# One ctx visit a step, upper NF4 comparisons on ScalarE, and probabilities stored query-major

**Trace summary.** The page is one execution under the profiler, slowest core; times in us unless marked ns, Lnnn a source line. Parts: engine busy times, 40 slices in busy tenths (PEclk is TensorE's granted clock), DMA queues, the critical chain, the costliest instruction groups (busy, mean ns, idle before and its releaser), DMA issues.

```text
span 1568.6 us, 29882 instructions
## 1 busy us (share of the span) xinstructions
PE 1527.9 (97%) x7572; PEld 1080.9 (69%) x7572; DVE 1230.7 (78%) x3031; ACT 876.1 (56%) x1950; POOL 489.9 (31%) x598
## 2 busy tenths in 40 slices
PE   6989999999999999999999999999979999999997
PEld 5866666666666666666666666666648888888886
DVE  6989999999999999999999999999974552444413
ACT  4556676666666766666667666666633432222211
POOL 0244444444444444444444444444410000000000
PEclk9989999999999999999999999999989999999998
DMA  8732322223223223232232222322423301010000
GB/s 283 244 118 67 93 64 78 82 64 84 75 67 92 64 73 87 64 84 75 67 93 64 79 81 64 87 73 68 116 77 82 81 21 41 0 53 0 27 1 27
DMA packets 110226, 119.91 MB, mean 76 GB/s; under 512 B 36977, under 2 KB 80113, under 8 KB 110193
## 3 DMA queue, kind: packets, MB, share of 16 engines
q1 hardware_dynamic: 109904, 118.71, 26.5%
q10 hardware_dynamic: 288, 0.79, 0.1%
HBM read 97.36 MB, written 22.02 MB: 76 GB/s over the span
## 4 chain that ended last, share of the span: by engine, by line
PE 92%; DVE 5%; DMA 1%; ACT 1%; SPq 1%; issue 1%; DVEq 0%; ACTq 0%
PE banks L392 17%; PE banks L495 15%; PE banks L394 15%; PE banks L393 15%; PE banks L481 15%; PE banks L504 3%; PE banks L470 2%; PE banks L474 2%; PE banks L473 2%; PE banks L472 2%; PE banks L471 2%; PE banks L526 1%; PE banks L516 1%; DMA x_all<-x_dram 1%; DMA m_rows<-m_st 1%
## 5 line engine op out<-in xcount | busy, mean ns | idle before, releaser
L893 POOL TENSOR_TENSOR w_neg<-below,w_neg 128x256 f32<-128x256 f32 x396 | 351.2, 887 | 327.0 <-DVE below L968 321.7
L797 ACT ACTIVATE prob<-banks,negmax 128x512 f32<-128x512 f32 x512 | 355.6, 694 | 172.9 <-DVE negmax L1208 169.5
L778 ACT ACTIVATE prob_t<-banks 128x512 f32<-128x512 f32 x512 | 307.3, 601 | 165.0 <-PE banks L481 150.7
L1208 DVE TENSOR_REDUCE negmax<-banks 128x1 f32<-128x512 f32 x512 | 348.2, 680 | 8.5 <-PE banks L394 3.3
L481 PEld LDWEIGHTS banks<-ident,prob 128*128 128x128 f32 x2048 | 249.7, 140 | 112.5 <-issue 52.9
L481 PE MATMUL banks<-ident,prob 128*128 128x128 f32 x2048 | 310.4, 274 | 1.4 <-ACT prob_t L778 1.4
L495 PE MATMUL banks<-prob_t,c_now 128*64 128x512 f32 x1024 | 247.7, 605 | 0.0
L392 PE MATMUL banks<-kv_lo,qe_hi 128*128 (+1 forms) x512 | 243.5, 476 | 4.0 <-DVE qe_lo L926 4.0
L394 PE MATMUL banks<-kv_hi,qe_hi 128*128 (+1 forms) x512 | 202.3, 395 | 0.0
L393 PE MATMUL banks<-kv_hi,qe_lo 128*128 (+1 forms) x512 | 201.3, 393 | 0.0
L972 DVE TENSOR_TENSOR w_pos<-w_pos,above 128x256 f32<-128x256 f32 x462 | 191.2, 414 | 2.3
(11 more groups left out here) (123 smaller groups left out, 2204.1 us busy)
## 6 DMA issues: line engine op xcount, KB each, us to landing
m_now<-m_rows SPq DMA_DIRECT2D x64, 512.0 KB, 3.3
inv_sum<-inv_row SPq DMA_DIRECT2D x128, 128.0 KB, 3.0
w_in<-w_ffn_dram SPq DMA_DIRECT2D x66, 128.0 KB, 2.7
dq<-w_out SPq DMA_DIRECT2D x66, 128.0 KB, 2.6
m_rows<-m_st SPq DMA_DIRECT2D x16, 512.0 KB, 3.9
c_now<-c_rows SPq DMA_DIRECT2D x64, 128.0 KB, 2.5
dq_in<-dq SPq DMA_DIRECT2D x22, 256.0 KB, 2.8
wn_in<-wq_nope_dram SPq DMA_DIRECT2D x16, 256.0 KB, 3.8
```

Of the source, the lines that this page charges most:

```text
L778: act.activation(m["prob_t"][:, u, s, :, t * P:(t + 1) * P], bank(4 + tau % 2).rearrange("p (j q) -> p j q", j=TB), ACT.Copy).then_inc(pro ...
L797: act.activation(m["prob"][:, tau, :], bank(tau % 4), ACT.Exp, bias=m["negmax"][:, tau:tau + 1], accum_out=m["rowsum"][:, u, tau:tau + 1]) ...
L893: pool.tensor_tensor(m["w_neg"][:, :], m["below"][:, i, :], m["minus1"][:, :] if i == 0 else m["w_neg"][:, :], ALU.add).then_inc(pool_step, 1)
L1208: dve.tensor_reduce(m["negmax"][:, tau:tau + 1], bank(tau % 4), AX_X, ALU.max, negate=True).then_inc(max_done, 1)
```

**Timings so far.**

| What | Value |
|---|---|
| Median of 3 runs | 1572.94 us |
| The profiled execution: its time, its span | 1571.51 us, 1568.6 us |
| PE / DVE / ACT / POOL busy over the span | 97% / 78% / 56% / 31% |
| Granted TensorE clock over the span | 0.991 |
| Chain that ended last | PE 92%, DVE 5% |
| L481 PE, transposes of the probabilities | 2048 records, 310.4 us |
| L495 PE, ctx product (two records a matmul) | 1024 records, 247.7 us |
| L504 PE, values product, from 600 to 800 us | 24 records, 12.3 us |
| L778 ACT, evacuation to `prob_t` | 512 x 601 ns |
| L797 ACT, exponentials | 512 x 694 ns |
| L972 DVE, sum of the upper levels, 256 columns | 462 x 414 ns |

**Reference program.**

```python
q = ((ln(x) @ Wq_c.T + bq_c) @ Wq_up.T + bq_up)             # 32 heads x (128 + 64)
kv = ln(x) @ Wkv_c.T + bkv_c                                # 64 latent + 64 rope, shared
k_nope, v = split(kv[..., :64] @ Wkv_up.T + bkv_up)         # per head, 128 + 128
attn = softmax(q @ k.T / sqrt(192))                         # 4 x 32 x 512 x 512
out = einsum('bhsv,Hv->bsH', attn @ v, Wo) + bo             # the heads are summed
x = x + ln(out)

# each of w1, w2 (1376 x 512), w3 (512 x 1376), in blocks of 64:
absmax = max(abs(block)); normalized = block / absmax
idx = searchsorted(bounds, normalized)                      # 15 bounds, 16 codes
w = NF4_CODE[idx] * absmax
h = silu(ln(x) @ dq1.T) * (ln(x) @ dq2.T)
x = x + ln(h @ dq3.T)
```

**Patch.** It does three things. (1) The four key tiles of `attend` run together in round 6 of the next step. (2) Upper comparisons 1 to 7 leave VectorE: ScalarE computes `Relu(2^60 * (w_n - bound))` into a ring of four tiles (`over`), and VectorE takes the minimum with the step height and adds it to the sum in one instruction; the levels sit in other rounds. (3) `prob_t` holds the queries with the tile index fastest (`q * 4 + t`), so ScalarE writes every fourth element; `ctx`, `inv_sum` and `osum` then have that order too, `normalise` reads and writes contiguously, and `sum_of_heads` puts the order right once a sequence. Some prelude tiles move, and the second chunk begins earlier in the prelude.

```diff
@@ TensorE, step
-                    if tau == 1 and not (isinstance(n, int) and n < 2):
-                        attend(n - 2, u, 2)
-                        attend(n - 2, u, 3)
                     if not (first and tau < 4):
                         transposes(k - 4, (tau + 4) % 8)
                     if tau == 6 and not first:
-                        attend(n - 1, 1 - u, 0)
-                        attend(n - 1, 1 - u, 1)
+                        for j in range(TB):
+                            attend(n - 1, 1 - u, j)
@@ ScalarE
+            def over(n, i):
+                act.wait_ge(scaled, 4 * n + 4)
+                if i > YS:
+                    act.wait_ge(added, POS * n + i - YS + 1)
+                act.activation(m["over"][:, i % YS, :], m["w_n"][:, :], ACT.Relu, scale=FAR,
+                               bias=m["bounds"][:, i:i + 1]).then_inc(over_done, 1)
@@ evacuate
-                act.activation(m["prob_t"][:, u, s, :, t * P:(t + 1) * P],
+                act.activation(m["prob_t"][:, u, s, :, :].rearrange("p j (q t) -> p j q t", t=TB)[:, :, :, t],
                                bank(4 + tau % 2).rearrange("p (j q) -> p j q", j=TB), ACT.Copy).then_inc(probt_done, 1)
@@ sum_of_heads
-                act.activation(m["o_now"][:, :], m["osum"][:, bass.ds(b * S, S)], ACT.Identity,
+                act.activation(m["o_now"][:, :].rearrange("p (t q) -> p t q", t=TB),
+                               m["osum"][:, bass.ds(b * S, S)].rearrange("p (q t) -> p t q", t=TB), ACT.Identity,
                                bias=m["bv_sum"][:, 0:1]).then_inc(o_now_done, 1)
@@ ScalarE, step
+            OVERS_AT = {2: (1,), 3: (2,), 5: (3, 4), 6: (5, 6), 7: (7,)}
+                    for i in OVERS_AT.get(tau, ()):
+                        over(n + LEAD, i)
@@ VectorE, level
-                to = m["w_pos"][:, u, :] if i == 0 else m["above"][:, i % 2, :]
...
-                dve.tensor_scalar(to, m["w_n"][:, :], BOUNDS[NEG + i], STEPS[NEG + i],
-                                  ALU.is_gt, ALU.mult).then_inc(above_done, 1)
+                if i == 0:
+                    dve.tensor_scalar(m["w_pos"][:, u, :], m["w_n"][:, :], BOUNDS[NEG], STEPS[NEG],
+                                      ALU.is_gt, ALU.mult).then_inc(added, 1)
...
                 if i >= 1:
-                    dve.wait_ge(above_done, (2 * POS - 2) * n + 2 * i)
-                    dve.tensor_tensor(m["w_pos"][:, u, :], m["w_pos"][:, u, :], m["above"][:, i % 2, :],
-                                      ALU.add).then_inc(above_done if i < POS - 1 else pos_done, 1)
+                    dve.wait_ge(over_done, (POS - 1) * n + i)
+                    dve.wait_ge(added, POS * n + i)
+                    dve.scalar_tensor_tensor(out=m["w_pos"][:, u, :], in0=m["over"][:, i % YS, :], scalar=STEPS[NEG + i],
+                                             in1=m["w_pos"][:, u, :], op0=ALU.min, op1=ALU.add).then_inc(added, 1)
@@ normalise
-                dve.tensor_tensor(m["ctx"][:, u, :].rearrange("p (t q) -> p t q", t=TB),
-                                  bank(7).rearrange("p (t q) -> p t q", t=TB),
-                                  m["inv_sum"][:, u, :].rearrange("p (q t) -> p t q", t=TB), ALU.mult).then_inc(ctx_done, 1)
+                dve.tensor_tensor(m["ctx"][:, u, :], bank(7), m["inv_sum"][:, u, :], ALU.mult).then_inc(ctx_done, 1)
@@ VectorE, step
-            LEVELS_AT = {1: (0,), 3: (1, 2), 4: (3,), 5: (4, 5), 6: (6,), 7: (7,)}
+            LEVELS_AT = {3: (0, 1), 4: (2,), 6: (3, 4, 5, 6), 7: (7,)}
```

More of the change, by code:

```diff
@@ L73 @@
 KEPT_AT = 90784
+YS = 4
+FAR = 2.0 ** 60
 def after(engine, semaphore, value):
@@ L98, in layout @@
         ("m_st", [P, 2, 2, 2, 2, P], F32R),
+        ("wn_in", [P, HP, 2, 2 * P], F32), ("over", [P, YS, CH], F32),
         ("xt_hi", [P, 2, HT, S], F32R), ("xt_lo", [P, 2, HT, S], F32R),
-        ("wn_in", [P, HP, 2, 2 * P], F32), ("wk_in", [P, HP, 2, C], F32), ("wr_in", [P, HP, 2, 2, ROPE], F32),
-        ("wq_hi", [P, HT, 2 * P], F32R), ("wq_lo", [P, HT, 2 * P], F32R), ("wkv_lo", [P, HT, P], F32R),
+        ("wk_in", [P, HP, 2, C], F32), ("wr_in", [P, HP, 2, 2, ROPE], F32),
+        ("wq_hi", [P, HT, 2 * P], F32R),
     ])
@@ L109, in layout @@
     quant = put(kept, [
-        ("w_in", [P, 2, CH], F32), ("w_n", [P, CH], F32), ("below", [P, NEG, CH], F32), ("above", [P, 2, CH], F32),
+        ("w_in", [P, 2, CH], F32), ("w_n", [P, CH], F32), ("below", [P, NEG, CH], F32), ("bounds", [P, POS], F32),
         ("w_neg", [P, CH], F32), ("w_pos", [P, 2, CH], F32), ("w_out", [P, 2, CH], F32), ("w_max", [P, 2, CH // BLK], F32),
@@ L125, in layout @@
         ("kv_f", [P, S], F32), ("wkv_hi", [P, HT, P], F32R), ("bqc", [P, 2], F32), ("bkvc", [P, 1], F32),
+        ("wq_lo", [P, HT, 2 * P], F32R), ("wkv_lo", [P, HT, P], F32R),
         ("bqn", [P, NH], F32), ("bqr", [P, NH], F32),
@@ L197, in block_kernel @@
         chunk_in, chunk_out = ([sem(f"{n}{u}") for u in range(2)] for n in ("chunk_in", "chunk_out"))
-        scaled, below_done, above_done, pos_done, pool_step, chunk_done = (
-            sem(n) for n in ("scaled", "below_done", "above_done", "pos_done", "pool_step", "chunk_done"))
+        scaled, below_done, over_done, added, pool_step, chunk_done = (
+            sem(n) for n in ("scaled", "below_done", "over_done", "added", "pool_step", "chunk_done"))
         m_loaded, c_loaded, wv_loaded = (
@@ L580, in _ @@
                 transposes(8 * (NP - 1) + tau, tau)
-            attend(NP - 2, 0, 2)
-            attend(NP - 2, 0, 3)
             turn_weights(0, 0)
@@ L718, in c_natural @@
                                ACT.Copy).then_inc(c_done, 1)
+            OVER_AT = ((), ()), ((1,), (2, 3)), ((4, 5), (6, 7)), ((1, 2), (3, 4))
+            B2 = B - 1
             def prelude(b):
@@ L722, in prelude @@
                 projection_hi(b, 0)
+                if b == 1:
+                    act.wait_ge(dve_consts, 2 + POS)
+                for i in OVER_AT[b][0]:
+                    over(b // B2, i)
                 m_hi(HP * b + 2)
@@ L727, in prelude @@
                     turned_x_hi(b + 1, 1)
+                for i in OVER_AT[b][1]:
+                    over(b // B2, i)
                 m_hi(HP * b + 3)
@@ L730, in prelude @@
                     queries_hi(0, 0, 0)
+                    over(1, 5)
                 projection_hi(b, 2)
@@ L736, in prelude @@
                     m_hi(HP * b + 4)
+                else:
+                    over(1, 6)
+                    over(1, 7)
                 c_natural(b)
@@ L894, in chunk @@
                                        m["minus1"][:, :] if i == 0 else m["w_neg"][:, :], ALU.add).then_inc(pool_step, 1)
-                pool.wait_ge(pos_done, n + 1)
+                pool.wait_ge(added, POS * n + POS)
                 pool.wait_ge(pool_step, (NEG + 1) * n + NEG)
@@ L903, in chunk @@
                                    ALU.mult).then_inc(chunk_done, 1)
-            pool.wait_ge(dve_consts, 3)
+            pool.wait_ge(dve_consts, 2 + POS)
             for n in range(2):
@@ L947, in chunk_scale @@
                 dve.wait_ge(scaled, 4 * n + 3)
-                after(dve, pos_done, n)
+                after(dve, added, POS * n)
                 dve.tensor_tensor(blocks(m["w_n"][:, :]), blocks(m["w_in"][:, u, :]),
@@ L1047, in levels @@
                         level(0, 0, HP * (b - 1) + i)
+                if b == B - 1:
+                    for i in of:
+                        level(1, 1, i)
             def prelude(b):
                 more = b + 1 < B
[L1051 to L1054, removed]
                 projection_lo(b, 0)
@@ L1057, in prelude @@
                     normalise_x(b + 1)
+                else:
+                    levels(b, (0, 1))
                 m_lo(HP * b + 2)
@@ L1063, in prelude @@
                 else:
-                    level(1, 1, 3)
+                    levels(b, (2, 3))
                 m_lo(HP * b + 3)
-                levels(b, (0, 1))
-                if not more:
+                if more:
+                    levels(b, (0, 1))
+                else:
                     queries_lo(0, 0, 0)
+                    levels(b, (4,))
                 projection_lo(b, 2)
@@ L1077, in prelude @@
                     m_lo(HP * b + 5)
-                levels(b, (3,))
+                    levels(b, (3,))
+                else:
+                    levels(b, (5, 6, 7))
                 if b == 0:
@@ L1081, in prelude @@
                     dve.memset(m["minus1"][:, :], float(_NF4[0])).then_inc(dve_consts, 1)
+                    for i in range(1, POS):
+                        dve.memset(m["bounds"][:, i:i + 1], -FAR * BOUNDS[NEG + i]).then_inc(dve_consts, 1)
                     begin_chunk(0)
-                if not more:
-                    for i in range(4, POS):
-                        level(1, 1, i)
+                if b == B - 2:
+                    begin_chunk(1)
             means(0, first=True)
```

**After the run.** New time over old: 1.0974, so slower.

The changed kernel takes 1725.56 us (median of 4 runs, 1723.2 to 1727.31) against 1571.45 us for the kernel before in the same session: ratio 1.0974, 95% interval 1.0943 to 1.1005. The forecast was 1554 us, range 1546 to 1606.

The account below looks back on a forecast made before the run. The prediction took TensorE to bound the attention steps at 16.55 us each. Saving one ctx visit's entry, 0.31 us a step, gave 1572.9 - 19 = 1554 us, range 1546 to 1606.

Parts of the forecast that it names:

- TensorE would keep the pace: In the 64 attention steps, TensorE sets the 16.55 us step; ScalarE, rising from 11.3 to 13.4 to 14.1 us, stays below.
- the long visit: In the ctx product, the 1.87 us visits merge into one of 3.6 us, in which ScalarE catches up.
- one visit saves 0.31 us a step, 19 us: On TensorE, dropping one of two ctx product visits saves 0.15 + 0.16 us a step, 19 us over 62 steps.
- the entry costs: Around a ctx visit on TensorE: 0.15 us in the transposes behind it, 0.16 us of the visit's own start.
- The price of the strided write: In ScalarE's eight evacuations a step: 0.4 us more each, at most 0.6, together 3.2 to 4.8 us a step.
- The prediction's way to a slower kernel: ScalarE's stride-four write brings it to 16.6 to 18.9 us a step, setting the pace: about 1610 us; chance of slower 0.30.
- VectorE loses some 3 us of work a step: Off the path, VectorE loses seven comparisons of 0.37 us and about 0.4 us of the 1.09 us normalisation each step.
- this buys nothing: In the attention steps, a change of VectorE's work alone gains nothing: 184.47 of 200 us busy, against TensorE's 200.

**Why the prediction was wrong.**

**The main cause.** ScalarE gets too late to what VectorE waits for, and VectorE, which works in order, then gets too late to the row maxima. The change makes ScalarE late in two ways. It nearly doubles the evacuation with a write of stride four, and it puts the seven comparison passes late and two of them ahead of the high part of the next queries. Both were undone, the second by making the comparisons about a round earlier and behind that high part; the one visit, ScalarE's comparisons and the new places of VectorE's levels were kept, and the kernel took 1556.15 us. With the late order alone it took 1671.74 us (+116), with the strided layout alone 1681.42 us (+125), with both 1725.56 us (+169). The two overlap, as both lengthen one thread: evacuations and comparisons on ScalarE, high part of the queries, low part on VectorE, four levels, the maxima of two rounds, and the exponentials and evacuations that follow them. TensorE stands at its end: from 300 to 1100 us of the changed kernel it waits 72.4 us for evacuations and 11.7 us for the low part, together 84.1 of its 85.4 us of idle time.

**That TensorE would keep the pace (fell).** The step that failed was the inference from totals: ScalarE with 13.4 to 14.1 us of work a step lies under the 16.55 us of a step on TensorE, so it would catch up in the long visit. ScalarE's total was right. With a contiguous evacuation and an early order ScalarE is busy for 668.74 of 800 us, 13.5 us in a step of 16.19 us, and TensorE for all 800. But with the same passes, also contiguous, in the late order ScalarE was busy for 609.60 of 800 us and VectorE for 661.48, neither near full, and the kernel took 1671.74 us. The timeline of the kernel after shows it: VectorE idle for 2.26 us before the queries' low part and 1.33 us before the seventh level, ScalarE idle for 1.65 us before the exponentials of round 7. The diff showed where each comparison and the high part stand, and the prediction put that order at nothing, without a reason.

**That one visit saves 0.31 us a step, 19 us (the entry costs right, the gain not had by itself).** One visit takes 3.58 us instead of 2 x 1.87, and the transposes behind the second visit go from 0.59 to 0.44 us, as forecast. Alone on the kernel before it gave 1575.11 us, ratio 1.0029: the scores of round 4 now wait for the low part of the queries and start 1.32 us after the values product, where they started 0.69 us after it. That wait is 0.29 us in each step, 19 us in all, and the kernel before had none. The gain appears once VectorE's first levels stand behind that low part and ScalarE is early: 1556.15 us against 1571.85 for the kernel before, 15.7 us.

**The price of the strided write (size right, its effect of another kind).** The prediction's way to a slower kernel was this write, at 0.4 to 0.6 us more for each evacuation, by the strided read of the normalisation. It measured 1127 against 601 ns, 0.53 us more, and ScalarE's busy time came to 16.7 us a step, the low end of the 16.6 to 18.9 us given for it. The Trainium skill's page "SBUF — State Buffer", section "Specifications (TRN2)", has 16-byte cachelines that want at least two hits a line for full bandwidth. The runs agree: with a stride of two elements, two to a line, the evacuation took 636 ns in the median, with four, one to a line, 1122 ns. But that way too took the time from the fuller engine. ScalarE did not set the pace by its load: the step took 18.81 us, and the write did its harm by delaying the high part of the queries and the evacuations that TensorE waits for. The 1610 us given for this way also lay above 1606 us, the upper end of the forecast's own range. On the kernel before, the strided layout alone costs 29 us (1600.51); beside early comparisons it costs 125 us.

**That VectorE loses some 3 us of work a step, and that this buys nothing (the size fell, the rule held only with the levels in their old places).** Per step, VectorE's busy time went from 15.15 to 15.02 us only. The seven comparisons and 0.40 us of the normalisation did go, but the seven comparisons that stayed on VectorE went from 280 to 507 ns each, and the seven additions of levels from 412 to 501 ns. These two take back 7 x 0.227 + 7 x 0.089 = 2.2 us; the mean grew because three comparisons and one addition of each step begin while GpSimd works, and then take 0.83 and 0.99 us. Whether a lighter VectorE pays depends on where its work stands. With the levels in their old places, moving seven comparisons to an early ScalarE changed nothing (1575.11 to 1576.57 us). In the new places, four levels in round 6 and none in round 1, it was worth 69 us (1625.11 to 1556.15 us). The places alone, all comparisons on VectorE, cost 50 us (1575.11 to 1625.11); with the comparisons on an early ScalarE they gained 20 us (1576.57 to 1556.15).

**What to carry to other kernels.**

An engine with a quarter of its time free can still set the pace if another engine waits in order for what it makes. When work moves to an engine, list what stands behind it in that queue and who waits for it, and put its passes a round ahead of their use and behind whatever is needed sooner. Before a layout is changed to make one engine's access contiguous, count how often the other engine now pays for the stride: here one normalisation a step gained 0.40 us and eight evacuations lost 0.53 us each.

**What the runs showed of the hardware.**

- ScalarE pays for a stride of four float32 in both directions: the write of 128 x 512 went from 601 to 1127 ns, and the sum of the heads, which reads with that stride and writes contiguously, from 712 to 1212 ns. VectorE's product with one strided read took 1086 ns, contiguous 683 ns.
- A VectorE comparison of 128 x 256 from SBUF to SBUF takes 0.28 us, and 0.83 us when a GpSimd addition has just begun. In the kernel with contiguous evacuation and early order:

```profile
602.90 0.76 POOL L917 TENSOR_TENSOR w_neg<-below,w_neg 128x256 f32<-128x256 f32 x1 [3.37 <-DVE below L988]
```

```profile
602.46 0.28 DVE L988 TENSOR_SCALAR below<-w_n 128x256 f32<-128x256 f32 x1
...
603.00 0.82 DVE L988 TENSOR_SCALAR below<-w_n 128x256 f32<-128x256 f32 x1
```

The second one starts 0.10 us into GpSimd's addition and ends 0.16 us after it (603.82 against 603.66). That agrees with the Trainium skill, page "SBUF — State Buffer", section "SBUF: two separate sides", which calls the port pair that VectorE and GpSimd share an exclusive lock for a whole instruction. Here three of the four levels in round 6 pay it, since each hands GpSimd its next addition. In the changed kernel, from 300 to 1100 us, 126 of these 295 comparisons, three a step, took 0.83 us on average, and all 126 began while a GpSimd instruction ran; none of the other 169 did, and none of them was slow. One addition of a level in each step meets the same and takes 0.99 us. What this adds to the loss was not tried by itself; the fastest kernel above pays for its comparisons too.
